# ScalarE's order in a software-pipelined modulated convolution: input copy and pair sums moved forward, the weight split a turn later

**Profile.** The page is one execution under the profiler, slowest core; times in us unless marked ns, Lnnn a source line. Parts: engine busy times, 40 slices in busy tenths (PEclk is TensorE's granted clock), DMA queues, the critical chain, the costliest instruction groups (busy, mean ns, idle before and its releaser), DMA issues.

```text
span 1486.5 us, 26920 instructions
## 1 busy us (share of the span) xinstructions
PE 1374.6 (92%) x8575; PEld 1284.0 (86%) x8575; DVE 906.5 (61%) x2134; ACT 798.8 (54%) x1609; POOL 791.5 (53%) x579
## 2 busy tenths in 40 slices
PE   3468999999999999999999999999999999999997
PEld 3248888888888888889999989999999999999997
DVE  5846677776776767877556665555545454555543
ACT  1047777777777776675544444454544454444430
POOL 5226666666666666665545444454545445454542
PEclk9979999999999999999999999999999999999999
DMA  4004444444444445344344242333324242423331
GB/s 128 15 27 126 129 118 118 134 144 137 118 118 132 139 140 127 110 119 117 98 101 111 70 138 70 117 89 105 101 86 121 69 138 69 125 82 113 94 96 59
DMA packets 85264, 157.72 MB, mean 106 GB/s; under 512 B 26393, under 2 KB 47394, under 8 KB 85090
## 3 DMA queue, kind: packets, MB, share of 16 engines
q1 hardware_dynamic: 84386, 155.41, 36.7%
q10 hardware_dynamic: 832, 1.73, 0.4%
HBM read 94.18 MB, written 33.56 MB: 86 GB/s over the span
## 4 chain that ended last, share of the span: by engine, by line
PE 70%; ACT 10%; POOL 6%; issue 4%; DVE 2%; ACTq 1%; POOLq 0%; DMA 0%; SPq 0%; DVEq 0%
PE psum L1433 23%; PE psum L1435 22%; PE psum L1434 22%; POOL vs_l L1090 5%; ACT vbuf L1199 2%; ACT vs_h L1155 2%; ACT u_h L1211 2%; PE psum L1486 2%; ACT x_h L1134 1%; ACT xs_h L1166 1%; ACT c_h L1140 0%; ACT xo L1215 0%; DVE gate L1361 0%; PE psum L1570 0%; PE psum L252 0%
## 5 line engine op out<-in xcount | busy, mean ns | idle before, releaser
L1433 PE MATMUL psum<-wt_h,u_h 128*128 128x386 f32 (+1 forms) x768 | 263.7, 343 | 2.4 <-DVE u_l L1320 2.4
L1435 PE MATMUL psum<-wt_h,u_l 128*128 128x386 f32 (+1 forms) x768 | 261.4, 340 | 0.0
L1434 PE MATMUL psum<-wt_l,u_h 128*128 128x386 f32 (+1 forms) x768 | 260.9, 340 | 0.0
L1306 DVE SCALAR_TENSOR_TENSOR a_l<-psum,tabs,a_h 128x512 fp32r<-128x512 f32 x128 | 95.6, 750 | 195.5 <-ACT a_h L1178 195.4
L1070 POOL TENSOR_TENSOR vbuf<-vbuf 128x512 f32<-128x512 f32 x64 | 97.4, 1521 | 168.4 <-ACT vbuf L1206 168.4
L1090 POOL TENSOR_TENSOR vs_l<-vm_f,vs_h 128x512 fp32r<-128x512 f32 x64 | 82.1, 1282 | 196.6 <-ACT vs_h L1155 193.3
L1084 POOL TENSOR_TENSOR vm_f<-vm_f 128x512 f32<-128x512 f32 x64 | 82.7, 1293 | 165.0 <-DVE vm_l L1300 165.0
L1095 POOL TENSOR_TENSOR xs_l<-xin,xs_h 128x1024 fp32r<-128x1024 f32 x64 | 141.0, 2203 | 46.2 <-ACT xs_h L1166 46.2
L1433 PE MATMUL psum<-a_h,vm_h 128*128 128x256 f32 x512 | 154.0, 301 | 9.9 <-ACT vbuf L1199 6.2
L1211 ACT ACTIVATE u_h<-psum 128x1024 fp32r<-128x1024 f32 x64 | 65.3, 1020 | 167.0 <-PE psum L1486 167.0
L1433 PEld LDWEIGHTS psum<-wt_h,u_h 128*128 128x128 f32 x768 | 144.9, 189 | 3.9 <-DVE u_l L1320 2.6
(11 more groups left out here) (292 smaller groups left out, 4057.3 us busy)
## 6 DMA issues: line engine op xcount, KB each, us to landing
vm_f<-vv SPq DMA_DIRECT2D x256, 112.0 KB, 2.6
xin<-in_x_ph_dram SPq DMA_DIRECT2D x32, 512.0 KB, 3.3
xr<-in_x_row_dram SPq DMA_DIRECT2D x32, 512.0 KB, 5.1
x1d<-xr SPq DMA_DIRECT2D x64, 256.0 KB, 3.2
xin<-x1d SPq DMA_DIRECT2D x32, 512.0 KB, 4.9
xr<-x1d SPq DMA_DIRECT2D x64, 256.0 KB, 5.5
xo<-in_b_base_dram SPq DMA_DIRECT2D x32, 512.0 KB, 3.8
out_dram<-xo SPq DMA_DIRECT2D x32, 512.0 KB, 2.9
```

What stands on the lines that cost most here:

```text
L1306: V.scalar_tensor_tensor(out=by_parity(a_l, b), in0=ps_x[:, b, :].rearrange("p (m r) -> p r m", r=2), scalar=tabs[:, c, T_S1, batch(t, b)] ...
L1433: nc.tensor.matmul(to, stat_h, mov_h, start=first_ and n == 0, stop=False, skip_group_check=True)
L1434: nc.tensor.matmul(to, stat_h, mov_l, start=False, stop=False, skip_group_check=True)
L1435: ins = nc.tensor.matmul(to, stat_l, mov_h, start=False, stop=end, skip_group_check=True)
```

**Starting point.**

| | before |
|---|---|
| time of the profiled execution / its span | 1488.26 us / 1486.5 us |
| TensorE matmul busy | 1374.6 us (92%) |
| VectorE, ScalarE, GpSimd busy | 61%, 54%, 53% |
| mean granted clock of TensorE | 0.991 of full speed |
| 60 to 400 us: matmul busy, granted clock | 303.00 of 340 us, 0.96 |
| 400 to 690 us: matmul busy, granted clock | 276.35 of 290 us, 0.99 |
| 690 to 1470 us: matmul busy, granted clock | 761.56 of 780 us, 1.00 |
| vs_l on GpSimd | 64 of 1282 ns |
| chain that ended last | PE 70%, ACT 10%, POOL 6% |

**Reference program.**

```python
x = x + attn(cond(x, cond_512, *cond_weights), *attn_params)     # attn: causal convolution with a kernel of length 1024
x = x + ffn(cond2(x, cond_512, *cond2_weights), W_base, b_base, W_router, A, B)
...
def _layer(x, style, w, b, mw, mb, typ):
    s = style @ mw.T + mb
    weight = SCALE * w * s[:, None, :, None]
    demod = lax.rsqrt(jnp.sum(weight * weight, axis=(2, 3)) + EPS)
    weight = weight * demod[:, :, None, None]
    ...                                                           # convolution by typ, plus bias, plus blur
```

**Patch.** On ScalarE the copy of the scaled input (`inputs_high`) goes ahead of `composed1`, and the weight chunk goes between the two, from its place behind `layer0`. `pair_sums` (vs_h) goes from behind the evacuation of pair 0 and `scaled3` to ahead of that evacuation in the first block, and to the head of the turn in the second. VectorE subtracts the chunk's low part a turn later, behind `scaled3`, and the chunk's load is issued behind the loads of the composed weights. The row ends get one more stage: GpSimd lays them out a turn later, behind vs_l; the first group starts a turn earlier.

```diff
--- before.py
+++ after.py
@@ -46,7 +46,7 @@
 T_IN, T_S1, T_B1, T_S2, T_B2, T_S3, T_B3, T_S4, T_BETA, T_BETA4, T_C0, T_C1, NTAB = range(13)
 GATE = 10
 
-EDGE_TURN = {2: 26, 3: 36}
+EDGE_TURN = {2: 25, 3: 36}
 NBLUR = 8
 LOW, HIGH = slice(0, C), slice(C, P)
 HALF = (LOW, HIGH)
@@ -949,9 +949,9 @@
             body(i)
         with eng.Fori(2, EDGE_TURN[2]) as i:
             body(i, 0)
-        for i in range(EDGE_TURN[2], EDGE_TURN[3] + 6):
+        for i in range(EDGE_TURN[2], EDGE_TURN[3] + 7):
             body(i)
-        with eng.Fori(EDGE_TURN[3] + 6, 61) as i:
+        with eng.Fori(EDGE_TURN[3] + 7, 61) as i:
             body(i, 1)
         for i in range(61, 66):
             body(i)
@@ -996,11 +996,6 @@
                     sp.wait_ge(in_lo, at(i + 1))
                     src = d["x_ph"] if s == 0 else x1d
                     sp.dma_start(xin[:, :, :], src[one(t), :, :, :].rearrange("t p b n -> (t p) b n")).then_inc(xin_in, 16)
-                if chunk(i, c):
-                    if not isinstance(i, int) or i:
-                        sp.wait_ge(w_lo, i)
-                    o = sp.snap(i * CHUNK) if not isinstance(i, int) else i * CHUNK
-                    sp.dma_start(wst[:, :], d["ffn"][:, bass.ds(o, CHUNK)]).then_inc(wst_in, 16)
                 if first(i - 1, c):
                     _, t = place(i - 1, c)
                     if not isinstance(t, int) or t:
@@ -1025,6 +1020,11 @@
                         for half_, o in ((LOW, 0), (HIGH, C)):
                             sp.dma_start(vm_ff[half_, b, o:o + 7 * C],
                                          vv[HALF[b], :, :].rearrange("p k c -> p (k c)")).then_inc(vm_in[b], 16)
+                if chunk(i, c):
+                    if not isinstance(i, int) or i:
+                        sp.wait_ge(w_lo, i)
+                    o = sp.snap(i * CHUNK) if not isinstance(i, int) else i * CHUNK
+                    sp.dma_start(wst[:, :], d["ffn"][:, bass.ds(o, CHUNK)]).then_inc(wst_in, 16)
                 if turn_is(i, TILES):
 
                     sp.wait_ge(s_lo, TILES)
@@ -1104,6 +1104,8 @@
                     pair_sums_low(i)
                 if first(i - 1, c):
                     sum_low(i - 1)
+                for e in edges(i, 2):
+                    edge_lay(nc, pool, sh, e)
                 if here(i):
                     combined(i)
                 if second(i - 1, c):
@@ -1117,8 +1119,6 @@
                     column_sums_low(i + 1)
                 if here(i + 2):
                     inputs(i + 2)
-                for e in edges(i, 1):
-                    edge_lay(nc, pool, sh, e)
 
             iterations(pool, body)
 
@@ -1216,16 +1216,18 @@
                   ps_x[:, :, :].rearrange("m b (j q c) -> m b j q c", q=2, c=C)[:, :, 0:3, 0, :], ACT.Copy).then_inc(odd_out, 1)
 
             def body(i, c=None):
+                if second(i, c):
+                    pair_sums(i)
                 if here(i - 1):
                     turned(i - 1)
                 if first(i - 1, c):
                     odd_times(i - 1)
+                if first(i, c):
+                    pair_sums(i)
                 if here(i):
                     pair_evacuated(i, 0, c)
                 if here(i + 2):
                     scaled3(i + 2, c)
-                if here(i):
-                    pair_sums(i)
                 if first(i - 1, c):
                     act.wait_ge(sum_ready, at(i - 1))
                     A(s_h[:, :, :].rearrange("m j (b c) -> m j b c", b=2), s_sum, ACT.Copy).then_inc(s_hi, 1)
@@ -1239,11 +1241,6 @@
                     A(bt_h, xo[:, :], ACT.Copy, scale=LORA).then_inc(bt_hi, 1)
                 if here(i + 1):
                     layer0(i + 1, c)
-                if chunk(i, c):
-                    o = slice(i * CHUNK, (i + 1) * CHUNK) if isinstance(i, int) else bass.ds(i * CHUNK, CHUNK)
-                    act.wait_ge(wst_in, 16 * (i + 1))
-                    A(wt_h[:, o], wst[:, :], ACT.Copy).then_inc(w_hi, 1)
-                if here(i + 1):
                     composed2(i + 1)
                     column_sums(i + 1)
                     pads(i + 1, c)
@@ -1255,8 +1252,13 @@
                     A(gate[:, 1:2], gate[:, 0:1], ACT.Exp).then_inc(act_exp, 1)
                 if here(i + 2):
                     inputs(i + 2, c)
+                    inputs_high(i + 2)
+                if chunk(i, c):
+                    o = slice(i * CHUNK, (i + 1) * CHUNK) if isinstance(i, int) else bass.ds(i * CHUNK, CHUNK)
+                    act.wait_ge(wst_in, 16 * (i + 1))
+                    A(wt_h[:, o], wst[:, :], ACT.Copy).then_inc(w_hi, 1)
+                if here(i + 2):
                     composed1(i + 2, c)
-                    inputs_high(i + 2)
 
             iterations(act, body)
 
@@ -1393,6 +1395,12 @@
                     blurs(i + 1)
                 if here(i + 2):
                     scaled3(i + 2, c)
+                if chunk(i - 1, c):
+
+                    n = i - 1
+                    o = slice(n * CHUNK, (n + 1) * CHUNK) if isinstance(i, int) else bass.ds(n * CHUNK, CHUNK)
+                    ve.wait_ge(w_hi, n + 1)
+                    V.tensor_tensor(wt_l[:, o], wst[:, :], wt_h[:, o].bitcast(F32), ALU.subtract).then_inc(w_lo, 1)
                 if turn_is(i, TILES + 1):
                     ve.wait_ge(bt_hi, 1)
                     V.scalar_tensor_tensor(out=bt_l, in0=xo[:, :], scalar=LORA, in1=bt_h.bitcast(F32),
@@ -1401,7 +1409,7 @@
                     ve.wait_ge(sh.edge_in, 64 * (e - 1))
                     edge_scale(nc, ve, sh, e, sh.xg[:, :, :])
                 for k, stage in enumerate((edge_ve0, edge_ve1, edge_ve2, edge_ve3)):
-                    for e in edges(i, 2 + k):
+                    for e in edges(i, 3 + k):
                         stage(nc, ve, sh, e, ps_p)
                 if here(i + 1):
                     layer0(i + 1, c)
@@ -1413,10 +1421,6 @@
                     residual(i - 1)
                 if here(i + 2):
                     composed1(i + 2, c)
-                if chunk(i, c):
-                    o = slice(i * CHUNK, (i + 1) * CHUNK) if isinstance(i, int) else bass.ds(i * CHUNK, CHUNK)
-                    ve.wait_ge(w_hi, i + 1)
-                    V.tensor_tensor(wt_l[:, o], wst[:, :], wt_h[:, o].bitcast(F32), ALU.subtract).then_inc(w_lo, 1)
                 if second(i - 1, c):
                     lora(place(i - 1, c)[1])
                     output(place(i - 1, c)[1])
```

**Effect.** Run time went down by 3.1%.

The kernel after the change took 1440.92 us (median of 4 runs, 1440.16 to 1441.76), the kernel before beside it 1487.64 us (median of 4, 1486.49 to 1488.88): the ratio is 0.9686, 95% interval 0.9669 to 0.9703, or 46.7 us less.

A forecast was written before the change was run, and what follows sets the result against it. TensorE was taken to bound both blocks, stopping for vs_l nearly every turn; 31 turns of 0.72 to 0.79 us and 31 of 0.70 give 44 to 46 us, less 1 us or so: 1444 us, 1437 to 1462 eight times in ten.

The forecast's parts named there:

- What a stop costs: Third's wait for vs_l, both blocks: each stop costs the distance of matmul starts, 0.72 us in the first, 0.70 in the second.
- The second block: Second block: vs_h ahead of u_h fits ScalarE's idle time, vs_l is ready long before third; 31 turns of 0.70 us.
- The first block: a pair of moves: First block: earlier input copy starts u_h 0.6 us earlier, paying for vs_h's 0.55 us; 31 turns of 0.72 to 0.79 us.
- Where pair 1 starts: First block, pair 1: starts about when it did; matmuls have no gap but third's, and nothing else is near binding.
- The steps priced at nothing: Weight split moves into VectorE's slack; the row ends' layout moves seldom and off the path; both priced at nothing.
- a microsecond held back: Whole kernel: 1 us or so kept back from the summed gain for the turns at the joints.
- The strongest way to a slower kernel: Chunk load behind four loads: landing 2 us late in 29 turns returns 58 us, about 1502 us; slower had chance 0.04.

**Why the prediction was right, and what it mis-sized.**

The main cause of the 46.7 us: before, TensorE stopped once in nearly every turn, in front of the group of matmuls called third, for vs_l, which GpSimd makes from ScalarE's vs_h. ScalarE came to vs_h late, behind u_h and the evacuation of pair 0. (Pair 0 and pair 1 are the two halves of the paired convolution; pair 1, right ahead of third, waits for that evacuation.) 34.3 us of idle in 62 waits stood in the profile before, none in the one after. Added up over the 64 turns of each trace, the distance from pair 1's last matmul to third's first was 52.6 us before and is 7.6 after: 45.0 us less.

**What a stop costs.** The prediction took the distance between the starts of two matmuls, 0.84 us less the usual 0.12, so 0.72 us in the first block and 0.70 in the second, and not the 0.56 and 0.53 us of idle in the profile. That held: with the pair sums moved in the second block alone, 31 waits with 15.5 us of listed idle vanished and the kernel became 20.9 us faster, 0.67 us for each. Listed idle begins at the modelled end of the last matmul, and that lies 0.16 us behind the moment at which the next could have started (0.28 - 0.12). The Trainium skill, "Perfetto Trace Analysis", section on the Tensor Engine Instruction, says that the end of a matmul in the profile is estimated from the instruction's size and not observed. This trace fits that: matmuls shown with 0.28 us follow each other at 0.12 us.

**The second block.** The step was that vs_h fits into ScalarE's idle time ahead of u_h, and that the stop goes whole, at 21.7 us. It went whole: with this move alone the kernel took 1467.76 us, 20.9 us less, and over the second block's 32 turns the distance at third summed to 24.6 us before and 3.8 then, 20.8 us less. The term was slightly large because the stop was about 0.60 us in the block's first turns and 0.70 in most behind them.

**The first block: a pair of moves.** The step was that the earlier input copy lets u_h start 0.6 us earlier, that this pays for the time vs_h takes ahead of pair 0's evacuation, and that vs_h ends 1.6 us earlier. In the trace after, u_h starts 0.60 us earlier and vs_h 1.62 us earlier, both counted from the transposes. The runs show that neither does it alone. With the pair sums moved alone, the wait for vs_l became one for the evacuation of pair 0 (20.8 us of idle in 31 waits), and the first block gave 8.0 us. With the input copy moved alone, vs_l stayed the last to come, and the kernel gained 9.7 us. With both moved the kernel took 1442.79 us, 45.8 us less, of which 24.9 us fall to the first block, 7.2 more than 8.0 and 9.7 make. In the turns shown, the copy's 0.60 us was worth only 0.29 us at pair 1 by itself, as pair 0's own matmuls then held the evacuation; with vs_h put into that room, both the 0.72 us at third and a little at pair 1 are won. One move opens room on ScalarE, the other spends it.

**Where pair 1 starts.** The prediction read the kernel before as having no gap but third's, and nothing else near binding. That reading was wrong: in the first block pair 1's first matmul started 0.54 us behind the one in front of it, where such matmuls start 0.15 us apart, held by the evacuation of pair 0. ScalarE, GpSimd and TensorE in the kernel before:

```profile
498.54 0.83 ACT L1199 ACTIVATE vbuf<-psum,tabs 128x512 f32<-128x512 f32 x1
...
500.39 1.28 POOL L1090 TENSOR_TENSOR vs_l<-vm_f,vs_h 128x512 fp32r<-128x512 f32 x1 [0.76 <-ACT vs_h L1155]
...
499.07 0.31 PE L1435 MATMUL psum<-c_h,cm_l 128*128 128x320 f32 x1
499.61 0.35 PE L1433 MATMUL psum<-a_h,vm_h 128*128 128x256 f32 x1 [0.23 <-ACT vbuf L1199]
```

It did no harm, since the step that counts held: pair 1 starts about when it did. It starts 0.48 us behind the matmul in front of it (485.22 - 484.74), and 0.23 us behind the end of the evacuation (484.99), as before (0.24); so some 0.33 us a turn are still lost there, which the listed idle of 0.17 us hides. The 0.06 us a turn did not add up: over 63 turns of both blocks the distances at pair 1 sum to 22.14 us before and 21.76 after, 0.4 us less, as a few single turns became longer (up to 0.66 us).

**The steps priced at nothing.** One of them was mis-sized: the row ends, which the prediction put off the path. In the kernel before, GpSimd's eight copies for them stood right ahead of vs_l in one turn of the first block:

```profile
584.07 2.75 POOL L227 COPY xe<-xg 64x96 f32<-64x96 f32 x8
586.90 1.26 POOL L1090 TENSOR_TENSOR vs_l<-vm_f,vs_h 128x512 fp32r<-128x512 f32 x1
```

That turn had the longest of the 62 waits, 2.7 us, or 2.98 us from start to start. And it cost more than the stop. TensorE had begun no matmul from 585.33 to 588.31 us; from about 588.5 us on the granted clock was at the lower of its two levels, 1.2 GHz, for some 3.5 us, and the work from third's first matmul to the next tile's first product took 3.91 us, where in the kernel with only the input copy and the pair sums moved the same work took 2.34 us at the full clock. TensorE in the kernel before, a stretch of it (the number behind the busy times, 0.51, is the granted clock as a share of full speed), then TensorE in the other kernel:

```profile
588.31 0.35 PE L1433 MATMUL psum<-as_h,vs_h 128*128 128x256 f32 x1 [2.70 <-POOL vs_l L1090]
...
592.22 0.64 PE L1433 MATMUL psum<-xs_h,m_h 128*128 128x512 f32 x1
```

```profile
590.00:592.00 2.00, 2.00 (x8) 1.60 (x8) 0.00 (x0) 0.95 (x2) 0.00 (x0) 0.51 0.57 122
```

```profile
566.98 0.36 PE L1435 MATMUL psum<-as_h,vs_h 128*128 128x256 f32 x1 [1.48 <-POOL vs_l L1090]
...
569.32 0.64 PE L1435 MATMUL psum<-xs_h,m_h 128*128 128x512 f32 x1
```

So this one turn lost 2.86 us at third and 1.6 us of clock, 3.7 us more than a usual turn's 0.70. With the two ScalarE moves alone the copies still stood ahead of vs_l and 1.5 us of idle stayed. In the kernel after the change they stand behind s_l, and nothing of the stop is left:

```profile
551.40 3.00 POOL L227 COPY xe<-xg 64x96 f32<-64x96 f32 x8
```

This is shown in the traces; what moving the row ends adds to the two ScalarE moves is too small to be told from nothing in the times.

**The number.** The prediction was 1444 us, the kernel took 1440.92. Of these 3 us one is no error of the working: it counted from 1488.67 us, and beside the result the kernel before took 1487.64. The forecast gain was 44.7 us, the measured one 46.7. By the traces, 45.0 us at third (24.1 in the first block, 2.9 of them in the turn of the row ends, and 20.9 in the second), 0.4 at pair 1 and 1.6 of clock make 47.0 us; the waits for c_l grew by 2.2 us of idle in two turns on the other side, and the rest was not traced. So the closeness is in part luck: a second block priced 0.8 us too high and a microsecond held back stand against the turn of the row ends. The same sums over the starts at third and pair 1 give 20.1, 27.0, 9.3 and 44.3 us for the pair sums in the second block alone, in both blocks, the input copy alone, and both moves, where 20.9, 28.9, 9.7 and 45.8 were measured.

**The strongest way to a slower kernel** was a weight chunk that lands late, since its load now stands behind four others. It did not come: the load is issued at 491.14 us (2.3 us is the median from issue to landing of the 29 chunks), ScalarE takes the chunk at 497.42, right behind the input copy with no idle in front of it. The queue's issues, then ScalarE:

```profile
488.51 2.44 SPq L1021 DMA_DIRECT2D vm_f<-vv  x4
491.14 0.44 SPq L1027 DMA_DIRECT2D wst<-in_ffn_dram  x1
```

```profile
496.45 1.06 ACT L1166 ACTIVATE xs_h<-xin 128x1024 fp32r<-128x1024 f32 x1
497.42 0.46 ACT L1259 ACTIVATE wt_h<-wst 128x320 f32 x1
```

**What to carry to other kernels.**

When a busy engine waits for a chain through two others, price the stop by the distance of its instructions' starts, and ask of each reordering what it pushes back: here vs_h moved forward alone turned a wait for vs_l into one for pair 0's evacuation, and only room made on ScalarE by another move gave the full gain. Two moves that gave 8.0 and 9.7 us alone were worth 24.9 us together here, so test such moves together before one is thrown away. Work that comes in a few turns only (the row ends) still stops the main engine if it stands ahead of a critical low part (2.98 us from start to start in one turn, and 1.6 us of clock behind it); it belongs behind it. And add up the starts over all turns: one turn of each trace said 0.06 us a turn at pair 1, the sum over 63 turns said 0.4 us in all.

**What the runs showed of the hardware.**

VectorE's subtraction for the weight chunk (`wt_l`, 320 elements, two SBUF inputs) took 481 ns on average before and 1616 ns in the kernel with only the input copy moved. There GpSimd's xs_l, which reads SBUF too, had moved ahead with the input copy and lay across it. The groups of VectorE's instructions from 150 to 640 us, first with the input copy alone moved, then after the whole change (count, then busy us, mean ns, idle before):

```profile
L1419 DVE TENSOR_TENSOR wt_l<-wst,wt_h 128x320 f32 (+1 forms) x27 | 43.6, 1616 | 0.0
```

```profile
L1403 DVE TENSOR_TENSOR wt_l<-wst,wt_h 128x320 f32 (+1 forms) x27 | 13.1, 486 | 0.0
```

One turn of the kernel before, then one of the kernel with the input copy alone moved, GpSimd and then VectorE in the timeline:

```profile
497.44 2.19 POOL L1095 TENSOR_TENSOR xs_l<-xin,xs_h 128x1024 fp32r<-128x1024 f32 x1 [1.31 <-ACT xs_h L1166]
...
497.02 0.48 DVE L1419 TENSOR_TENSOR wt_l<-wst,wt_h 128x320 f32 x1
498.76 1.23 DVE L1320 TENSOR_TENSOR u_l<-psum,u_h 128x1024 fp32r<-128x1024 f32 x1 [1.25 <-ACT xo L1215]
```

```profile
489.80 2.20 POOL L1095 TENSOR_TENSOR xs_l<-xin,xs_h 128x1024 fp32r<-128x1024 f32 x1
...
490.73 1.61 DVE L1419 TENSOR_TENSOR wt_l<-wst,wt_h 128x320 f32 x1
492.27 1.21 DVE L1320 TENSOR_TENSOR u_l<-psum,u_h 128x1024 fp32r<-128x1024 f32 x1
```

xs_l ends at 492.00 and wt_l, begun at 490.73, at 492.34, 0.34 us later: it looks as if it had waited for xs_l's end and then done most of its 0.48 us. The Trainium skill, "SBUF — State Buffer", section "SBUF: two separate sides", says that VectorE and GpSimd share one pair of ports as an exclusive lock, which whoever starts first holds for the whole instruction, and that a VectorE instruction with two SBUF inputs needs it against a GpSimd instruction that reads SBUF. The trace agrees: xs_l keeps its length (2.20 us here, 2.19 before) and wt_l alone grows, by 1.1 us. u_l, which reads PSUM and one SBUF input, is not held: in the kernel before it began at 498.76 while xs_l ran to 499.63, and took 1.23 us; here it runs behind xs_l and takes 1.21.

The chunk's split a turn later avoids this: behind scaled3 it takes 486 ns on average. It was worth nothing that the times can show: with the collision in 27 turns (1614 ns on average) the kernel with the input copy and the pair sums moved took 1442.79 us, and no wait of TensorE for wt_l is listed there.

What stays open: the split of the last microsecond or two between the moved chunk and the moved row ends, which were not run alone, and why the waits for c_l grew.
